# First score products a unit sooner, norm a unit sooner, a two-queue preamble, and result scatters that wait for TensorE

**Profile.** How to read it: one execution, slowest core, us unless ns; L and a number is a source line. 1 busy time by engine, 2 the same in 40 slices (tenths; PEclk the granted TensorE clock), 3 DMA queues, 4 the chain that set the end, 5 groups by cost and what they waited for, 6 DMA issues and landing times. The chain is left out here.

```text
span 798.8 us, 34438 instructions
## 1 busy us (share of the span) xinstructions
PE 683.4 (86%) x13946; PEld 545.4 (68%) x13946; DVE 515.2 (64%) x1623; ACT 371.7 (47%) x546; POOL 431.8 (54%) x483
## 2 busy tenths in 40 slices
PE   4589989999998999998999998987999999999100
PEld 2367766767666676676676766766999999999000
DVE  7625656667666576665766665754788666766176
ACT  2133433434434344343443433334767777777048
POOL 8520325446535355364544654445777777777745
PEclk9889999999999999999999999998999999999655
DMA  5884425344455244543634444003433533332197
GB/s 150 223 252 136 122 71 164 103 127 140 125 144 133 72 144 124 140 135 85 166 101 127 139 112 142 19 21 94 134 95 107 152 111 107 108 107 72 53 348 284
DMA packets 84028, 103.61 MB, mean 130 GB/s; under 512 B 15936, under 2 KB 70592, under 8 KB 83872
## 3 DMA queue, kind: packets, MB, share of 16 engines
q1 hardware_dynamic: 75232, 83.57, 36.2%
q0 software_dynamic: 8640, 17.84, 7.0%
HBM read 60.12 MB, written 40.79 MB: 126 GB/s over the span
## 5 line engine op out<-in xcount | busy, mean ns | idle before, releaser
L758 DVE TENSOR_REDUCE neg_max<-score_ps 128x16 f32<-128x1024 f32 x109 | 133.3, 1223 | 125.2 <-PE score_ps L1170 122.6
L281 POOL DMA_INDIRECT slots<-rows_sb,slot_at x128 | 128.8, 1006 | 143.4 <-PE o_ps L1223 116.6
L670 ACT ACTIVATE prob<-scoret_ps 128x1024 f32<-128x1024 f32 x112 | 114.6, 1023 | 151.1 <-PE scoret_ps L1170 151.0
L537 POOL DMA_INDIRECT results<-scaled_sb,result_at x142 | 136.4, 961 | 43.1 <-issue 38.5
L1223 PE MATMUL o_ps<-v_sb,prob 128*32 128x18 f32 x7168 | 92.1, 188 | 14.7 <-issue 13.9
L1223 PEld LDWEIGHTS o_ps<-v_sb,prob 128*32 128x32 f32 x7168 | 77.5, 111 | 27.7 <-issue 20.5
L1207 PE MATMUL scoret_ps<-max_rows,half 128*64 128x512 bf16 x448 | 68.5, 385 | 9.4 <-DMA max_rows<-maxt_sb 9.4
L703 ACT CAST w_slot<-wgu_sb 128x1024 fp32r x71 | 74.6, 1051 | 0.4 <-issue 0.3
L1190 PE MATMUL scoret_ps<-bias_hl,fold 128*64 128x512 f16 x448 | 70.3, 392 | 3.2 <-issue 2.3
L1182 PE MATMUL score_ps<-bias_hl,fold 128*64 128x512 f16 x436 | 66.3, 383 | 6.8 <-DVE neg_max L758 6.8
L1170 PE MATMUL scoret_ps<-blocks,stack 128*64 128x256 f16 x920 | 71.6, 278 | 0.0
(11 more groups left out here) (177 smaller groups left out, 1508.4 us busy)
## 6 DMA issues: line engine op xcount, KB each, us to landing
scratch<-qk_hl SPq DMA_DIRECT2D x128, 128.0 KB
stack<-scratch SPq DMA_DIRECT2D x32, 512.0 KB
blocks<-scratch SPq DMA_DIRECT2D x128, 128.0 KB
xin<-slots SPq DMA_DIRECT2D x71, 130.0 KB, 2.3
blocks<-results SPq DMA_DIRECT2D x16, 512.0 KB, 6.4
x_sb<-in_x SPq DMA_DIRECT2D x16, 256.0 KB
out<-y_sb SPq DMA_DIRECT2D x16, 256.0 KB, 3.8
results<-scaled_sb,result_at POOLq DMA_INDIRECT x142
```

Source lines behind the costliest of these rows:

```text
L281: nc.gpsimd.indirect_dma_start(slots, bass.IndirectOffsetOnAxis(ap=slot_at[:, k % 2, n:n + 1], axis=0), rows_sb[:, k % 2, n // TT, n % TT, ...
L537: pool.indirect_dma_start(results, bass.IndirectOffsetOnAxis(ap=result_at[s % RBUF][:, t:t + 1], axis=0), scaled_sb[:, s % RBUF, t, :], No ...
L670: act.activation(prob[:, (par + u) % 2, :], scoret_ps[:, :, :].rearrange("p b c -> p (b c)"), ACT.Exp).then_inc(exp_done, 1)
L758: dve.tensor_reduce(neg_max[:, par, v, :], ps[:, :, :].rearrange("p b (h k) -> p (b h) k", k=W), AX_X, ALU.max, negate=True).then_inc(max_ ...
```

**Old kernel.**

- median of 3 runs: 798.53 us (795.58 to 804.17)
- profiled execution: 800.57 us, span 798.8 us
- TensorE (PE) busy: 683.4 us, 86%
- VectorE (DVE) busy: 515.2 us, 64%
- GpSimd (POOL) busy: 431.8 us, 54%
- ScalarE (ACT) busy: 371.7 us, 47%
- 0 to 40 us (preamble): PE busy 20.6 us
- 80 to 560 us (most attention steps): PE busy 446.5 of 480 us
- 600 to 760 us (slot stage): PE busy 140.3, POOL 119.6 of 160 us
- 760 us to the end (last pass): PE busy 0, DMA share 0.84

**Reference program.**

```python
x = layernorm(x + attention(x))
x = layernorm(x + moe(x))

def attention(x):                      # H = 16 heads, D = 8, S = 256
    q, k, v = heads(x @ Wq + bq), heads(x @ Wk + bk), heads(x @ Wv + bv)
    # windows of 64 tokens every 32, and one more over the last 64
    for each window w:
        s = q[w] @ k[w].T * D**-0.5 + pos_bias
        merged[w] += softmax(s) @ v[w]
    return (merged / times_covered) @ Wo + bo

def moe(x):                            # E = 8 experts, hidden 256
    vals, idx = top_k(x @ router_w.T, 2)
    g = sigmoid(vals); g = g / (g.sum(-1) + 1e-10)
    for e in range(8):
        h = silu(x @ w_gate[e]) * (x @ w_up[e])
        out += gate_of(e) * (h @ w_down[e])
```

**Patch.** In the preamble the biases of Q and K get a semaphore of their own, and are turned later. The split of the second half of the first sequence pair moves to VectorE; the stores of the second halves and two of the block loads are issued by ScalarE instead of SyncE; clearing max_rows moves from VectorE to GpSimd; some waits move. In the steps, the first score product of step i+2 and its maximum move from turn NU + 1 to turn NU, ahead of the value projection; norm moves from turn 2 to turn 1; the eighth slot scatter of a step moves into the next step, behind its first transposed scores. In the slot stage each result scatter first waits for a product of TensorE: the first of chunk s for the y of chunk s+1, the second for the gate and up products of chunk s+3.

```diff
         y_out = [sem(f"y_out{n}") for n in range(4)]
-        N_QK, N_CONST = 4, 4
+        N_QK, N_CONST = 2, 4
         LINKS = 15
...
                 step(i, i % 2, i == 0, i == STEPS - 1)
+        def store_half(eng, k, par, n):
+            eng.wait_ge(halves, 4 * k + 2 * n + 2)
+            eng.nop(nofuse=True)
+            for c in range(C):
+                part = c % 2 if n == 0 else c // 2
+                eng.dma_start(scratch[par, n, :, c, :, :].rearrange("j r t -> r j t"),
+                              qk_hl[:, n, part, :]).then_inc(scratched, 16)
+        def block_in(eng, par, n, j, signal):
+            eng.dma_start(blocks[32 * j:32 * j + 32, par, 1 - n, :, j, :],
+                          scratch[par, 1 - n, j].rearrange("c (d g) t -> (c d) g t", g=G)).then_inc(signal, 16)
...
                     for n in range(2):
-                        sp.wait_ge(halves, 4 * k + 2 * n + 2)
-                        settle(sp)
-                        for c in range(C):
-                            part = c % 2 if n == 0 else c // 2
-                            sp.dma_start(scratch[par, n, :, c, :, :].rearrange("j r t -> r j t"),
-                                         qk_hl[:, n, part, :]).then_inc(scratched, 16)
+                        store_half(sp, k, par, n)
...
-                def stacks(k, par, n, signal):
+                def stacks(k, par, n, signal, js=range(4)):
...
                                  scratch[par, n].rearrange("j c (d g) t -> (j c d) g t", g=G)).then_inc(signal, 16)
-                    for j in range(4):
-                        sp.dma_start(blocks[32 * j:32 * j + 32, par, 1 - n, :, j, :],
-                                     scratch[par, 1 - n, j].rearrange("c (d g) t -> (c d) g t", g=G)).then_inc(signal, 16)
+                    for j in js:
+                        block_in(sp, par, n, j, signal)
...
                 load(1, 1)
-                halves_out(0, 0)
+                store_half(sp, 0, 0, 0)
                 landed(0)
-                stacks_s(0, 0)
+                stacks(0, 0, 0, s_stacked, range(2))
                 stacks_t(0, 0)
                 load(2, 0)
-                halves_out(1, 1)
+                store_half(sp, 1, 1, 0)
                 landed(1)
...
-                def split(k):
+                def split(k, ns=range(2)):
                     after(pool, scratched, 16 * 2 * C * k)
-                    for n in range(2):
+                    for n in ns:
                         pool.wait_ge(qk_copied, 2 * k + n + 1)
...
                     for t in range(HT):
+                        if t == 0:
+                            pool.wait_ge(y_ps, min(s + 2, SLOT_CHUNKS))
+                        else:
+                            pool.wait_ge(up_ps, min(s + 4, SLOT_CHUNKS))
+                        settle(pool)
                         pool.indirect_dma_start(results, bass.IndirectOffsetOnAxis(ap=result_at[s % RBUF][:, t:t + 1], axis=0),
...
                         make_fill()
+                    if i >= 3:
+                        pool.wait_ge(st_ready, NU * i + 1)
+                        settle(pool)
+                        scatter(i - 3, NU)
                     if not first:
...
                             scatter(i - 2, u)
-                        scatter(i - 2, NU)
...
                 pool.wait_ge(v_cleared, 1)
-                split(0)
+                split(0, (0,))
                 pool.wait_ge(consts_in, 16 * N_CONST)
...
                 split(1)
+                pool.memset(max_rows[:, :, :], 0.0).then_inc(rows_cleared, 1)
                 link(pool.memset(diag[:, :, :, :], 0.0))
...
                              qk_f[:, n, 0:P].rearrange("p (j r) -> p r j", j=4)).then_inc(w_turned, 1)
-                act.mul(b_qs[:, :], b_q[:, :], SCALE).then_inc(bqs_ready, 1)
-                act.wait_ge(bqs_ready, 1)
...
-                for k in range(2):
-                    xt_copy(k, k)
-                    qk_copy(k)
+                xt_copy(0, 0)
+                act.wait_ge(bqk_in, 32)
+                act.mul(b_qs[:, :], b_q[:, :], SCALE).then_inc(bqs_ready, 1)
+                act.wait_ge(bqs_ready, 1)
+                qk_copy(0)
+                store_half(act, 0, 0, 1)
+                xt_copy(1, 1)
+                act.wait_ge(cleared, 1)
+                act.wait_ge(scratched, 16 * 2 * C)
+                act.nop(nofuse=True)
+                for j in range(2, 4):
+                    block_in(act, 0, 0, j, s_stacked)
+                qk_copy(1)
...
                 v_copy(0, 0, 1)
+                store_half(act, 1, 1, 1)
                 all_steps(act, step)
...
-                for par in range(2):
+                def clear(par):
                     dve.memset(blocks[:, par, :, :, :, :].rearrange("p n g j t -> p (n g j t)").bitcast(F32),
...
+                clear(0)
+                dve.wait_ge(qk_copied, 2)
+                dve.wait_ge(halves, 2)
+                settle(dve)
+                dve.tensor_copy(qk_hl[:, 1, 0, :], qk_f[:, 1, :]).then_inc(halves, 1)
+                dve.wait_ge(halves, 3)
+                dve.tensor_tensor(qk_hl[:, 1, 1, :], qk_f[:, 1, :], qk_hl[:, 1, 0, :], ALU.subtract).then_inc(halves, 1)
                 dve.wait_ge(bias_in, 64)
...
                                   ALU.subtract).then_inc(dve_made, 1)
-                dve.memset(max_rows[:, :, :], 0.0).then_inc(rows_cleared, 1)
+                clear(1)
...
                                 max_copy(i + 1)
+                        if u == NU and there(i + 2):
+                            maximum(i + 2, par, 0)
                         if u == 0 and not first:
...
                             normalise(i, par, u - 1)
-                        if u == 2 and not first:
+                        if u == 1 and not first:
                             norm(i - 1)
...
                             places(i - 1, 1 - par)
-                        if u == NU + 1 and there(i + 2):
-                            maximum(i + 2, par, 0)
...
                     for n, w in enumerate((w_q, w_k)):
+                        if k == 0:
+                            pe.wait_ge(w_turned, n + 1)
                         pe.matmul(bank[n][:, :], w[:, :], xt_sb[:, par, :], start=True, stop=True).then_inc(qk_ps, 1)
...
                                 turn_x(i + 2, par)
+                        if u == NU and there(i + 2):
+                            bias_s(i + 2, 0)
+                            scores(i + 2, par, 0)
                         if u == NU and there(i + 1):
...
                                 bias_t(i + 1, 0)
-                            if there(i + 2):
-                                bias_s(i + 2, 0)
-                                scores(i + 2, par, 0)
                         if u == NU and last:
                             turn(0)
+                        if first and u == 2:
+                            pe.wait_ge(constants, 1)
                         if u >= 2:
...
                     turn_x(k, k)
-                    if k == 0:
-                        pe.wait_ge(w_turned, 2)
                     project_qk(k, k)
...
                 turn_maxima(0, 0)
-                pe.wait_ge(constants, 1)
                 all_steps(pe, step)
```

More of the change, by code:

```diff
@@ L207, in build @@
         rank_ps, scattered = sem("rank_ps"), [sem(f"scattered{n}") for n in range(2)]
-        qk_in, consts_in = sem("qk_in"), sem("consts_in")
+        qk_in, bqk_in, consts_in = sem("qk_in"), sem("bqk_in"), sem("consts_in")
         ident_made, v_cleared = sem("ident_made"), sem("v_cleared")
@@ L307, in _ @@
                     sp.dma_start(dst[:, :], src.rearrange("(j r a) -> r j a", j=4, a=1),
-                                 allow_slow_non_contiguous=True).then_inc(qk_in, 16)
+                                 allow_slow_non_contiguous=True).then_inc(bqk_in, 16)
                 for dst, src in ((w_v, wv), (w_o, wo)):
```

**Estimate beforehand.** TensorE was taken to limit the attention steps, and GpSimd, nearly the limit in the slot stage, to set the end. 798.5 less 4.5 (preamble) less 3.5 (steps) gave 790.5 us, range 783 to 798.

**Effect.** Faster: a run takes 1.8% less time than it did.

The changed kernel took 784.42 us (median of 10 runs, 779.62 to 787.61) against 798.78 us for the kernel before in 10 runs. The ratio is 0.9822 (95% interval 0.9783 to 0.9861): 14.4 us less by the medians.

What follows compares the result with a forecast made beforehand.

Steps and rivals of the forecast that it cites:

- the attention steps: In the steps, scores a unit sooner remove TensorE's 6.0 us maximum waits and part of 4.2 us for o_sb; net 3 to 4 us.
- the preamble: Before the steps, stores and stacks on two queues bring the row maxima to TensorE 4 to 5 us earlier, hidden by nothing later.
- a shorter cover of the last context product: In the steps, only the ranks and one bias product precede that product while VectorE normalises; charged 0.2 us a step.
- late blocks: In the steps, the last blocks transfer lands about 3 us later, without slack; a few tenths a step may return as wait.
- Norm a unit sooner: In the attention steps, the earlier norm fills idle VectorE time; no size of its own was given.
- Waits before the result scatters: In the slot stage, the added waits never bind, their handling hides in the 0.30 us gap; the stage keeps its length.
- The strongest way to the other side: In the slot stage, each added wait and no-op widens the scatter gap by 0.1 us, 140 times, 14 us; time 804 us.

**Why the prediction was right, and what it undersized.**

I forecast 790.5 us with a range of 783 to 798; 784.42 us were measured. The time lies in the range, near its lower end, and the direction was right. The sum behind it was right in kind and wrong in its two sizes: it took 3.5 us off for the attention steps, where the score move alone brought about 12, and 4.5 us for the preamble, where 2 to 3 are left for it. The two errors partly cancel, so that the time fell into the range is in part luck. Point by point:

- **Main cause, shown.** A step of the attention has nine turns. The move of the first score product, with its maximum, from the ninth turn to the eighth (turn NU) makes the gain. Done alone in the kernel before it gave 783.08 us (ratio 0.9852, 0.9788 to 0.9917), about the whole change; with it alone undone the changed kernel took 794.96 us, and could not be told from the kernel before (ratio 0.9964, 0.9926 to 1.0001).
- **Attention steps: right mechanism, term too small.** I forecast 3 to 4 us net. In the traces 15 steps took 480.92 us before and 464.49 after. I sized the term from the 6.0 us in which TensorE waited for the row maximum, and these did vanish. With the product only swapped ahead of a bias product in the ninth turn, and the maximum ahead of the arithmetic of the slots on VectorE, they vanished too, for a gain of 4.2 us. What I left out is the second part: TensorE stood still without a named cause inside the rows of 64 small products with the values. Taking only such standstills of 0.25 us and more in the eighth turn, they come to 5.2 us in the kernel before, 5.2 with the product swapped within the ninth turn, and 0.9 in the changed kernel. Over eight kernels they come to 5.2 to 5.6 us where no score product stands ahead of that row, and to 0.9 to 1.5 us where it does. Why the product ahead shortens them is not shown.
- **The gain needs both moves together, shown.** With the product moved on TensorE and the maximum left on VectorE behind the arithmetic of the slots, the standstills of the eighth turn did fall to 0.9 us, but the waits for the maximum grew from 6.0 to 14.1 us and the kernel took 802.03 us, 0.5% slower than before.
- **Sum of the steps.** TensorE's idle time in the 15 steps fell by 11.1 us. 6.0 us of waits and 4.3 of standstills in the eighth turn make 10.3 of them; the other waits changed both ways and nearly cancel. TensorE's busy time fell by 5.3 us, of which 4.6 lie in four steps where the kernel before had a granted clock below 1.00; after one of its standstills, of 2.74 us, the granted clock was 0.50. Whether that gain belongs to the change is open, since it hangs on single long standstills in other turns, and their lengths differ from profile to profile without an order. The spans of the two profiles are 18.9 us apart and the medians 14.4, so this pair overstates the gain.
- **Charges that did not come.** I took off 0.2 us a step for a shorter cover of the last context product, and a few tenths for late blocks. The waits for the normalised output were 4.2 us before and 3.6 after, and late blocks cost 0.9 us, once.
- **Preamble: right in kind, about half the size.** I forecast 4 to 5 us. The maxima reached TensorE 3.1 us earlier (first transposed scores at 38.87 for 41.95 us), and 2.2 us were left at the start of the second step (73.03 for 75.27). My estimate took the maxima to be ready sooner as well; they were ready at 34.67 us after 34.24, since the split and the clearing of blocks, in their new order, now hold VectorE until 26 us. The preamble alone was not run, nor the move of the eighth slot scatter. With all but the score move kept, 2.3 us by the medians are left, which fits the preamble but is not clear of nothing.
- **Norm a unit sooner: no effect that the noise lets through.** Put back alone, the kernel took 784.69 us, though the four norm instructions of one step take 2.8 us there and 1.11 in the changed kernel.
- **Waits before the result scatters: no effect on their stage, as forecast.** GpSimd needs 177.5 us from the powers to the last scatter with them and 177.7 without, 1.26 us from scatter to scatter. The strongest way to the other side, 0.1 us more on each scatter and 804 us, did not come.

**What to carry to other kernels.**

Look in the "issue" rows for a standstill that no semaphore explains and that keeps to a place of the program. Here such standstills came to 5.2 us, and with 12 longer products put between two rows of small ones they came to 0.9. Moving a product ahead helps only if its consumer moves ahead in its own engine's order; else the engine that makes the product comes sooner to a wait that ends no sooner (802.03 us instead of 783.08). Time saved on an engine for which nobody waits (1.0 us of VectorE a step) brought nothing that could be measured.

**What the runs showed of the hardware.**

TensorE's standstills keep to places of the program. In successive steps of the kernel before and of the one with the product swapped, those of turn NU (the eighth turn of a step) leave x11, x28, x45, x62 of the 64 products, 17 further in each step, whatever the kernel's times. Two of them, four steps apart, in the kernel before:

```profile
230.96 0.71 PE L1223 MATMUL o_ps<-v_sb,prob 128*32 128x18 f32 x62 [0.99 <-issue]
...
364.08 0.21 PE L1223 MATMUL o_ps<-v_sb,prob 128*32 128x18 f32 x2 [1.04 <-issue]
```

Four steps of 17 would lead from 62 to 130, and the row has x2: the places come round again after 128 products. Each product is a weight load and a matmul, so that is 256 instructions. The same holds of turns 5 and 6, and in the changed kernel too. The page's instruction queue moved 112 packets with 1.84 MB, about 16.4 KB each. The Trainium skill, page "Advanced Engine Details and Errata", section "ISA Cache", says that a line of the instruction cache is 16 KB or 256 instructions. The packets' size and the distance of the places agree with it. That the standstill is the wait for the next line is my reading of these; no run here showed it by itself.

The long ones come beside heavy transfers. In the eight profiles there are 14 standstills of 1.5 us and more, all in turn 5, and from 1 us ahead of each to its end the DMA share was 0.56 to 0.85. No run varied the transfers alone, so this is a coincidence of rows and not a shown cause.

A long standstill can cost twice. The kernel before, busy time by engine, then granted clock, DMA share and GB/s:

```profile
256.00:260.00 4.00, 1.34 (x49) 1.07 (x46) 2.37 (x10) 1.45 (x2) 1.67 (x1) 1.00 0.77 162
260.00:262.00 2.00, 1.92 (x47) 1.20 (x48) 1.03 (x6) 0.00 (x0) 0.62 (x1) 0.76 0.07 15
262.00:264.00 2.00, 2.00 (x37) 1.25 (x37) 0.68 (x4) 1.02 (x1) 0.41 (x1) 0.50 0.10 33
264.00:268.00 4.00, 3.84 (x153) 3.11 (x147) 1.83 (x7) 1.01 (x2) 1.27 (x1) 0.94 0.51 155
```

TensorE was busy 1.34 of 4 us, and then had 0.76 and 0.50 of its clock (0.50 is the 1.2 GHz level) for about 4 us. It does not always happen. Of the 14 long standstills four, of 2.04, 2.06, 2.12 and 2.74 us, were followed by a granted clock of about 0.6 over the next 4 us. The other ten kept 1.00, among them one of 2.26 us with the norm put back, and the longest of the changed kernel:

```profile
222.02 0.34 PE L1258 MATMUL o_ps<-v_sb,prob 128*32 128x18 f32 x18 [1.96 <-issue]
```

VectorE's norm took 1.11 us for four instructions while GpSimd was idle, and 2.8 us beside GpSimd's scatter and addition. The Trainium skill, page "Advanced Engine Details and Errata", section "GPSIMD Details", says that GpSimd shares a read and a write interface with VectorE, in conflict with some forms of VectorE's instructions. The two durations agree with it; no run here shows of which form the norm is.
